# An attention map taken from correlations of the input at 13 distances instead of from convolved rows of q and k

**Profile.** How to read it: one execution, slowest core, us unless ns; L and a number is a source line. 1 busy time by engine, 2 the same in 40 slices (tenths; PEclk the granted TensorE clock), 3 DMA queues, 4 the chain that set the end, 5 groups by cost and what they waited for, 6 DMA issues and landing times. The chain is left out here.

```text
span 11234.1 us, 228513 instructions
## 1 busy us (share of the span) xinstructions
PE 10271.5 (91%) x76604; PEld 9475.6 (84%) x76604; DVE 7578.7 (67%) x19436; ACT 3281.9 (29%) x3654; POOL 5476.2 (49%) x5025
## 2 busy tenths in 40 slices
PE   0999999788889998999979998999969999999989
PEld 0999999555589998998879998998859999999964
DVE  6444544333367786878878886876568888888854
ACT  0222222333222452014422451035553333333310
POOL 0777775333344554555545554554435545555510
PEclk9999999899989999999989999997779999999999
DMA  7877775899954357769855457779877878787879
GB/s 189 169 158 159 154 154 118 184 215 214 209 150 152 126 179 164 174 155 219 196 147 179 135 178 153 178 171 214 208 164 126 132 131 134 128 135 128 132 227 363
DMA packets 1569034, 1910.15 MB, mean 170 GB/s; under 512 B 849194, under 2 KB 1439888, under 8 KB 1477648
## 3 DMA queue, kind: packets, MB, share of 16 engines
q1 hardware_dynamic: 1568272, 1900.88, 74.9%
HBM read 781.57 MB, written 578.81 MB: 121 GB/s over the span
## 5 line engine op out<-in xcount | busy, mean ns | idle before, releaser
L750 POOL TENSOR_TENSOR rl_wide<-rl_wide,rl_state 96x512 f32<-96x512 f32 x510 | 820.1, 1608 | 769.8 <-ACT rl_state L664 769.8
L279 PE MATMUL du_sum<-du_high,sw_down_high 96*96 96x256 f32 x6132 | 1086.6, 286 | 73.8 <-DVE du_high L341 45.7
L279 PE MATMUL du_sum<-du_low,sw_down_high 96*96 96x256 f32 x6132 | 1120.9, 291 | 24.6 <-DVE du_low L345 24.5
L279 PE MATMUL du_sum<-du_high,sw_down_low 96*96 96x256 f32 x6132 | 1078.6, 284 | 0.0
L1501 PE MATMUL gf_four<-gf_full_high,l_w_hid_full_high 128*128 128x256 f32 x3072 | 884.2, 288 | 50.3 <-DMA gf_left<-gf_full_high 45.1
L352 POOL TENSOR_TENSOR du_low<-du_lines,du_high 96x128 fp32r<-96x128 f32 (+1 forms) x1024 | 616.5, 602 | 609.8 <-DVE du_lines L342 609.8
L279 PEld LDWEIGHTS du_sum<-du_high,sw_down_high 96*96 96x96 f32 x6132 | 829.7, 164 | 83.5 <-DVE du_high L341 48.8
L967 POOL TENSOR_TENSOR gf_full_low<-gf_sums,gf_full_high 96x2080 fp32r<-96x2080 f32 x128 | 596.2, 4657 | 615.8 <-DVE gf_hid_a L1585 610.8
L352 POOL TENSOR_TENSOR rl_low<-rl_lines,rl_high 96x128 fp32r<-96x128 f32 (+1 forms) x1024 | 616.9, 602 | 547.5 <-DVE rl_lines L342 547.5
L1501 PE MATMUL gf_four<-gf_full_low,l_w_hid_full_high 128*128 128x256 f32 x3072 | 870.1, 283 | 5.0 <-DMA gf_left<-gf_full_low 5.0
L1501 PE MATMUL gf_four<-gf_full_high,l_w_hid_full_low 128*128 128x256 f32 x3072 | 873.2, 284 | 0.0
(11 more groups left out here) (219 smaller groups left out, 29657.5 us busy)
## 6 DMA issues: line engine op xcount, KB each, us to landing
up<-du_wide SPq DMA_DIRECT2D x32, 3072.0 KB, 18.2
rl_wide<-up SPq DMA_DIRECT2D x128, 768.0 KB, 15.9
rl_wide<-x SPq DMA_DIRECT2D x128, 768.0 KB, 17.1
x<-rl_wide SPq DMA_DIRECT2D x128, 768.0 KB, 11.8
down<-du_lines SPq DMA_DIRECT2D x28, 3072.0 KB, 20.0
right<-rl_lines SPq DMA_DIRECT2D x28, 3072.0 KB, 23.3
du_wide<-x SPq DMA_DIRECT2D x32, 2048.0 KB, 10.4
du_lines<-down SPq DMA_DIRECT2D x28, 2048.0 KB, 8.9
```

What stands on the lines that cost most here:

```text
L279: mm = self.nc.tensor.matmul(self.half_line(r, c), w[0:kk, k, :], x[0:kk, (r - 1) % RING, 2 * c:2 * c + 2, k:k + PAIRS], start=(n == 0 and ...
L750: nc.gpsimd.tensor_tensor(at, at, by_sub_block(row), ALU.add).then_inc(placed, 1)
```

**Timings so far.**

- time, median of 3: 11177.83 us (11147.81 to 11192.12)
- profiled execution: 11236.1 us, span 11234.1 us
- granted TensorE clock, mean of the span: 0.958
- weights of q and k, then statistics and scale: from 0 to about 270 us
- gram stage, first convolution matmul to last addition to the gram matrix: 288.8 to 1942.4 us
- TensorE, VectorE, ScalarE, GpSimd busy over the span: 91%, 67%, 29%, 49%

**Reference program.**

```python
qkv = conv_general_dilated(gn(x), qkv_w, ...)             # 1x1, 48 -> 144
qkv = conv_general_dilated(qkv, dw_w, ..., groups=3 * c)  # 3x3, each channel alone, zero border
q, k, v = split(qkv, 3, axis=1)                           # each 48 x 65536
q, k = l2_normalize(q), l2_normalize(k)
attn = softmax(einsum('bhcn,bhdn->bhcd', q, k) * temperature)   # 48 x 48 for each batch
out = einsum('bhcd,bhdn->bhcn', attn, v)
x = x + conv_general_dilated(out, proj_w, ...)
```

**Patch.** The 3x3 convolutions of q and k are linear, so their gram matrix follows from the products of x with itself at row distances 0 to 2 and column distances -2 to 2. The new `correlation_phase` reads x with the pixels on the partitions, in 64 chunks of 128 x 3456 numbers (4 rows by 8 columns for each partition, with the border that the distances need), a layout that the host arranges. It subtracts the group means, splits the numbers into a high and a low part, and adds the products of pairs of neighbouring pixels up in PSUM over a batch. The statistics are read tile by tile beside it: the first batch's ahead of it, the next batch's in the first eight chunks of a batch. The new `gram_phase` combines the correlations with the weights and takes away what the zero border makes different, in fp32 matmuls of a few hundred columns at most. The weights of v, prepared before together with those of q and k, get a small stage of their own. `kernels_phase` loses its branch for q and k.

```diff
-def stats_phase(nc, src, stats):
...
-def gram_phase(nc, src, scale, shift, weights, gram):
...
+CHUNK = 4
+REACH = 3
+RUN = 8
+CHUNKS = H // 4 // CHUNK
+LINE = (RUN + 4) * C
+SPAN = 5 * C
+SIDE = 2 * C
+SPLITS = 2
+STAT_TILES = 3
+MEAN_AT = CHUNKS // 2 + 2
+def correlation_phase(nc, p, stats, group_avg, first, second):
+    with Phase(nc, "co") as ph:
+        NR = CHUNK + REACH - 1
+        NCH = CHUNKS * B
+        raw = [ph.sb(f"raw{k}", [128, NR, LINE]) for k in range(2)]
+        high = [ph.sb(f"high{k}", [128, NR, LINE], F32R) for k in range(SPLITS)]
+        low = [ph.sb(f"low{k}", [128, NR - 1, LINE], F32R) for k in range(SPLITS)]
+        pair = [ph.sb(f"pair{k}", [128, CHUNK, RUN, 2, C], F32R) for k in range(SPLITS)]
+        tiles = [ph.sb(f"tile{k}", [C2, 2 * NB * SUB]) for k in range(STAT_TILES)]
+        mask = ph.sb("mask", [128, LINE])
+        centre = [ph.sb(f"centre{k}", [128, LINE]) for k in range(2)]
+        mv = ph.sb("mv", [C2, 2])
+        ones, means = ph.sb("ones", [C2, 128]), ph.sb("means", [C2, 128])
+        x_side, x_rest = ph.ps("x_side"), ph.ps("x_rest")
+        y_next = [ph.ps(f"y_next{k}") for k in range(REACH - 1)]
+        spread = ph.ps("spread")
+        mask_in, raw_in = ph.sem("mask_in"), [ph.sem(f"raw_in{k}") for k in range(2)]
+        tile_in, used = [ph.sem(f"tile_in{k}") for k in range(STAT_TILES)], ph.sem("used")
+        vec, averaged, broadcast = ph.sem("vec"), ph.sem("averaged"), ph.sem("broadcast")
+        centred, rounded, rest = ph.sem("centred"), ph.sem("rounded"), ph.sem("rest")
+        pair_high, pair_low = ph.sem("pair_high"), ph.sem("pair_low")
+        conved, taken, evacuated = ph.sem("conved"), ph.sem("taken"), ph.sem("evacuated")
         block = ph.block()
+        def own(tile):
+            return tile[:, 0:CHUNK, 2 * C:(RUN + 2) * C].rearrange("p r (a c) -> p r a c", c=C)
         @block.sync
         def _(sp):
+            def load(n):
+                sp.dma_start(raw[n % 2][:, :, :].rearrange("p r j -> p (r j)"), p["x_chunks"][n]).then_inc(raw_in[n % 2], 16)
+            def load_tile(i):
+                k = i % STAT_TILES
+                if i >= STAT_TILES:
+                    sp.wait_ge(used, i - STAT_TILES + 1)
+                for part in (UPPER, LOWER):
+                    sp.dma_start(tiles[k][part], p["x"][i % NB, i // NB][part]).then_inc(tile_in[k], 16)
+            def load_tiles_for(n):
+                b, k = n // CHUNKS + 1, n % CHUNKS
+                if b < B and k < NB // 2:
+                    for j in range(2):
+                        load_tile(NB * b + 2 * k + j)
+            sp.dma_start(mask[:, :], p["x_mask"]).then_inc(mask_in, 16)
+            for i in range(NB):
+                load_tile(i)
+                if i >= NB - 2:
+                    load(i - NB + 2)
+            load_tiles_for(0)
+            for n in range(NCH):
+                if n + 2 < NCH:
+                    for read in (rest, pair_high, pair_low):
+                        sp.wait_ge(read, n + 1)
+                    load(n + 2)
+                load_tiles_for(n + 1)
+        @block.vector
+        def _(dve):
+            def measure(i):
+                k = i % STAT_TILES
+                dve.wait_ge(tile_in[k], 32 * (i // STAT_TILES) + 32)
+                for part in range(4):
+                    ins = nc.vector.bn_stats(stats[:, i // NB, 4 * (i % NB) + part, :],
+                                             tiles[k][:, part * 512:(part + 1) * 512])
+                ins.then_inc(used, 1)
+            def average(b):
+                dve.wait_ge(used, NB * (b + 1))
+                if b:
+                    dve.wait_ge(averaged, b)
+                nc.vector.bn_aggr(mv[:, :], stats[:, b, :, :].rearrange("p n s -> p (n s)")).then_inc(vec, 1)
+                dve.wait_ge(vec, b + 2)
+                if b:
+                    dve.wait_ge(broadcast, b)
+                nc.vector.tensor_scalar(means[:, :], ones[:, :], mv[:, 0:1], None, ALU.mult).then_inc(averaged, 1)
+            def centre_of(b):
+                dve.wait_ge(broadcast, b + 1)
+                for a in range(RUN + 4):
+                    at = slice(a * C, (a + 1) * C)
+                    ins = nc.vector.tensor_tensor(centre[b % 2][:, at], spread[:, 0:C], mask[:, at], ALU.mult)
+                ins.then_inc(taken, 1)
+            nc.vector.memset(ones[:, :], 1.0).then_inc(vec, 1)
+            for i in range(NB):
+                measure(i)
+            average(0)
+            dve.wait_ge(mask_in, 16)
+            def pair_rest(n):
+                dve.wait_ge(rounded, n + 1)
+                nc.vector.tensor_tensor(pair[n % SPLITS][:, :, :, 1, :], own(raw[n % 2]), own(high[n % SPLITS]), ALU.subtract)\
+                    .then_inc(pair_low, 1)
+            for n in range(NCH):
+                b, k = n // CHUNKS, n % CHUNKS
+                if k == 0:
+                    centre_of(b)
+                    dve.wait_ge(taken, b + 1)
+                dve.wait_ge(raw_in[n % 2], 16 * (n // 2) + 16)
+                for r in range(NR):
+                    part = slice(0, 96 if k == CHUNKS - 1 and r >= CHUNK else 128)
+                    ins = nc.vector.tensor_tensor(raw[n % 2][part, r], raw[n % 2][part, r], centre[b % 2][part], ALU.subtract)
+                ins.then_inc(centred, 1)
+                if n:
+                    pair_rest(n - 1)
+                if b + 1 < B:
+                    if k < NB // 2:
+                        for j in range(2):
+                            measure(NB * (b + 1) + 2 * k + j)
+                    elif k == NB // 2:
+                        average(b + 1)
+            pair_rest(NCH - 1)
         @block.scalar
         def _(act):
+            def take(b):
+                act.wait_ge(conved, CHUNKS * (b + 1))
+                nc.scalar.copy(first[:, b, :, 0:SIDE], x_side[0:C2, 0:REACH * SIDE].rearrange("p (r j) -> p r j", r=REACH))\
+                    .then_inc(evacuated, 1)
+                nc.scalar.copy(first[:, b, :, SIDE:SPAN], x_rest[0:C2, 0:REACH * (SPAN - SIDE)].rearrange("p (r j) -> p r j", r=REACH))\
+                    .then_inc(evacuated, 1)
+                for k in range(REACH - 1):
+                    nc.scalar.copy(second[:, b, k, :], y_next[k][0:C2, 0:SPAN + C]).then_inc(evacuated, 1)
+            act.sem_inc(evacuated, 4)
+            for n in range(NCH):
+                if n >= SPLITS:
+                    act.wait_ge(conved, n - SPLITS + 1)
+                if n % CHUNKS == SPLITS - 1 and n >= CHUNKS:
+                    take(n // CHUNKS - 1)
+                act.wait_ge(centred, n + 1)
+                nc.scalar.copy(high[n % SPLITS][:, :, :], raw[n % 2][:, :, :]).then_inc(rounded, 1)
+                nc.scalar.copy(pair[n % SPLITS][:, :, :, 0, :], own(raw[n % 2])).then_inc(pair_high, 1)
+            take(B - 1)
         @block.gpsimd
         def _(pool):
+            for n in range(NCH):
+                pool.wait_ge(rounded, n + 1)
+                nc.gpsimd.tensor_tensor(low[n % SPLITS][:, :, :], raw[n % 2][:, 1:NR, :], high[n % SPLITS][:, 1:NR, :], ALU.subtract)\
+                    .then_inc(rest, 1)
         @block.tensor
         def _(pe):
+            def spread_mean(b):
+                pe.wait_ge(averaged, b + 1)
+                if b:
+                    pe.wait_ge(taken, b)
+                nc.tensor.matmul(spread[:, 0:C], means[:, :], group_avg[:, 0:C], start=True, stop=True).then_inc(broadcast, 1)
+            def pixels(high, low, pair, y, a, b, begin, end):
+                for at in (a, a + 1):
+                    w = pair[:, y, at].rearrange("p q c -> p (q c)")
+                    for k, (s, lo, hi) in enumerate(((x_side, C * at, C * at + SIDE), (x_rest, C * at + SIDE, C * at + SPAN))):
+                        if begin and at == a:
+                            pe.wait_ge(evacuated, 4 * b + k + 1)
+                        nc.tensor.matmul(s[0:C2, 0:REACH * (hi - lo)], w, high[:, y:y + REACH, lo:hi],
+                                         start=begin and at == a, stop=end and at == a + 1)
+                for k in range(REACH - 1):
+                    if begin:
+                        pe.wait_ge(evacuated, 4 * b + k + 3)
+                    mm = nc.tensor.matmul(y_next[k][0:C2, 0:SPAN + C], high[:, y, C * (a + 2):C * (a + 4)],
+                                          low[:, y + k, C * a:C * a + SPAN + C], start=begin, stop=end)
+                return mm
+            spread_mean(0)
+            for n in range(NCH):
+                b, k = n // CHUNKS, n % CHUNKS
+                if k == MEAN_AT and b + 1 < B:
+                    spread_mean(b + 1)
+                for ready in (rest, pair_high, pair_low):
+                    pe.wait_ge(ready, n + 1)
+                for y in range(CHUNK):
+                    for a in range(0, RUN, 2):
+                        mm = pixels(high[n % SPLITS], low[n % SPLITS], pair[n % SPLITS], y, a, b, k == 0 and y == 0 and a == 0,
```

(204 more changed lines are left out.)

96 lines of the change are left out of this document (20 added, 76 removed).

**Predicted.** The new buffer chain, not TensorE, was to set the pace: chunks 1174 us, front 75, norm 15, small products 110 to 120, about 1380 in place of 1942, so 10,630 us. No range given; the adverse case was about 11,280 us.

**Outcome.** Run time went down by 5.3%.

The kernel with the change takes 10582.47 us (median of 4, 10576.77 to 10590.65) against 11180.92 us before; the ratio is 0.947, with a 95% interval of 0.9449 to 0.9491. That is 598 us less.

The account below looks back on a forecast made before the run.

Parts of the forecast that it names:

- The sum: Whole stretch up to the attention: 40 x 15.2 + 24 x 23.6 = 1174 us plus smaller terms, about 1380 in place of 1942.
- the front: Ahead of the chunks: the first batch's statistics and the first fill, 75 us.
- The pace of a plain chunk: Chunks without statistics: load, centring and pairing follow one another and set the pace, about 15.2 us for each of 40.
- a chain over one buffer: Chunks: a raw buffer is reloaded only after VectorE took the low half of its pairs, behind the next chunk's centring.
- the chain's terms: Each chunk: load of 1.77 MB about 8 us, six subtractions 4.5 us, then one of 1536 elements 1.9 us.
- TensorE's 14.4: TensorE in each of 64 chunks: 2016 columns a pair at about 0.45 ns, 0.9 us a pair, about 920 us in all.
- The chunks with statistics: In 24 chunks two statistics tiles (1.57 MB, 5.4 us of VectorE) come between loads and lengthen the chunk to about 23.6 us.
- The small terms: Around the chunks: first statistics and fill 75 us, norm 15, small fp32 products, rings and taps about 110 to 120.
- scale and shift: The norm, forecast at 15 us.
- The new gram stage with the weights of v: The small fp32 products, rings and taps, forecast at about 110 to 120 us.
- The strongest way to the other side: Chunks: partly idle TensorE at the lower clock throughout, 28.8 us a chunk, stretch 2040 us, about 11,280 in all; no chance given.

**Why the prediction was right, and where its reasons were not.**

The main cause of the 598 us is that the stage which makes the gram matrix went at TensorE's pace and has far less to do on TensorE now, and that the second chain of the old stage went with it. Before, 128 strips of eight image rows took 12.9 us each, 1654 us. Now there are 64 chunks, sixteen to a batch, with 32256 matmul columns each. At TensorE's pace a chunk takes 15.2 us, which would be 973 us in all; the 24 chunks beside which the next batch's statistics are read take 6.4 us more, and with a few us at each change of batch that makes 1136 us. That TensorE's columns price the new stage is shown: with 29% of its columns computed once more, the work behind the stage began 141 us later, and the chunks without statistics took 19.0 us. That TensorE alone does not explain the gain is shown too: with three of the four gram products of the old kernel left out, TensorE was busy for 226 us less, but the stage was shorter by only 113 us, because GpSimd and ScalarE, in turns over one buffer, need about 12.0 us a strip. The new form takes work from both chains: its GpSimd work is 6.4 us of a 15.2 us chunk. Around the stage, what lies ahead of it fell from 289 to 84 us, and what lies between it and the attention grew from 5 to 162 us. That makes 565 us; the other 33 lie in later code that the change doesn't touch and that varied by as much from run to run.

Point by point:

- **The sum.** About 1380 us were forecast for everything up to the attention, and 1381.9 us were measured. That it fits so closely is luck: the chunks took 38 us less than forecast (1136 for 1174), the small products after them about 34 us more, the front 9 us more. The time of 10,630 us was 48 us too long. Of these, 12 lie in the forecast's own rounding (11,178 less 560 is 10,618), 5 in the stretch itself, and the rest in the untouched code.
- **The pace of a plain chunk, 15.2 us: right number, wrong reason.** The forecast held that a chain over one buffer sets it, the load, then the centring, then the pairing, and that TensorE needs only 14.4 us. This is the step that failed. With a third of the matmuls left out the chain went at 14.0 us on average; in the kernel as it is, TensorE waits 1.4 us of 110 there and so sets the pace itself. Its work was priced at 0.45 ns a column and costs 0.47 (15.2 us over 32256). The number 15.2 was luck, for the working does not give it: the chain's terms, 8, 4.5 and 1.9 us, add up to 14.4. The first of them is wrong as well, since 1.77 MB at the 280 to 300 GB/s that it goes by take about 6.1 us and not 8. The rates it goes by make 4.6 and 2.1 us of the other two, so that the chain comes to 12.8 us, below TensorE's 14.4: worked out rightly, the forecast's own numbers name TensorE. Measured were 7.0 us for the load from issue to landing, 4.1 us for six centring steps with GpSimd quiet, and 1.75 us for the pairing. The chain looks as long as TensorE's work in the trace of the kernel after, since GpSimd's subtraction, held back by TensorE's pace, then collides with the centring and stretches it. (A start of a matmul every 0.112 us in the old stage was a small misreading too: 2591 starts in 300 us make one every 0.116 us.)
- **The chunks with statistics, 23.6 us forecast, 21.6 us measured: right place, price not worked out.** The forecast said that two tiles come between the loads and add 8.4 us, without saying of what; loading them and measuring them come to 5.4 us each by the numbers it goes by. The runs show where the 6.4 us come from: the tiles are issued behind the next chunk's load, VectorE waits for them ahead of centring and pairing, TensorE waits for the pairs and then runs its first few us at the lower clock. With only the order of the two issues exchanged, these chunks fell to 15.3 us and the time to 10,422 us. So it is the price of the order, not of the bytes or the work.
- **Statistics beside the work.** With all of them read ahead, the kernel took 10,558 us, 0.943 (0.9396 to 0.9465) of the time before against 0.947 (0.9449 to 0.9491): nothing was hidden, because the 24 longer chunks cost 158 us and the reading ahead 136 us.
- **The small terms.** The front was 84 us (75 forecast), scale and shift 13 (15). The new gram stage with the weights of v took about 150 us against 110 to 120 forecast, the largest miss of these. Its fp32 products ran at a granted clock of 0.50, the lower level, for all of its 139 us; what they would take at 1.00 no run shows.
- **The strongest way to the other side**, TensorE at the lower clock throughout the chunks, did not come about: the granted clock was 0.94 over the 64 chunks, 1.00 in those without statistics and 0.87 in a stretch with them, where TensorE was busy 104 of 140 us. A small part of it did, about 53 us by an estimate from the busy time of a matmul in these two stretches (0.176 and 0.155 us).

**What to carry to other kernels.**

Price a replaced stage by its two slowest engines, not by the one that bounds it: what a change takes from the first is paid out only down to the pace of the second, unless the change removes that as well. When loads for side work share a queue with the main loads, issue the side loads first, a step ahead of their use: here the move of one line was worth 160 us. Without it, reading beside the main work was worth nothing; with it, 135 us (10,422 us beside 10,558 with everything read ahead). Two chains of nearly equal length look alike in one trace, and only shortening one of them tells which holds the other. And add a forecast's terms up once more before choosing between two such chains: here the ranking hung on a sum that was off by 2.4 us.

**What the runs showed of the hardware.**

Six centring steps on VectorE, each with both inputs in SBUF, took 4.08 us with GpSimd quiet and 5.2 to 7.0 us in chunks without statistics, where GpSimd's subtraction was still running when they began. The second chunk of the kernel after shows it best (GpSimd's row, then VectorE's six):

```profile
71.38 6.58 POOL L1237 TENSOR_TENSOR co_low<-co_raw,co_high 128x2880 fp32r<-128x2880 f32 x1 [70.91 <-ACT co_high L1229]
...
72.86 9.06 DVE L1198 TENSOR_TENSOR co_raw<-co_raw,co_centre 128x576 f32<-128x576 f32 x6
```

The six take 9.06 us, 5.0 more than alone, about what was left of GpSimd's instruction (5.1 us) when they began, and the longest single step of the run is 6.96 us against a median of 0.75; GpSimd's own 6.58 us are close to its mean of 6.42. Three later chunks, from 1014 to 1052 us, agree: where 3.0, 1.2 and 2.4 us of the subtraction were left, the six steps took 2.9, 1.1 and 2.2 us more than alone. So VectorE waits for GpSimd's whole instruction; they don't share. The other way round shows where columns were added: a subtraction that began 0.05 us behind a pairing step of 1.76 us on VectorE took 7.95 us, 1.5 us more than its mean. The Trainium skill, "SBUF — State Buffer", section "Who interferes with whom", says that a VectorE instruction with two SBUF inputs contends with a GpSimd instruction that reads SBUF, over a shared port pair that is locked exclusively, and that the order of issue decides which of them waits. The trace agrees.

TensorE's granted clock stayed at 0.50 through the 139 us of the new gram stage, although it was busy 116 us of them, with 584 records of small fp32 matmuls; in the 13 us before, it had been all but idle. It was 1.00 in the chunks where it waited 1.4 of 110 us.
